# Last stage of a convolution/expert network kernel: engines take different groups of blocks, register loads come in fours, padding is split between two queues

### What does this kernel compute?

```python
def _L1_ffn_ref(x, gate_w, gate_b, w1, w2, w3):        # x: 8192 tokens x 64
    logits = jnp.einsum('bsd,de->bse', x, gate_w) + gate_b
    probs = jax.nn.softmax(logits, axis=-1)
    top_probs, top_idx = jax.lax.top_k(probs, 2)
    top_probs = top_probs / jnp.sum(top_probs, axis=-1, keepdims=True)
    dispatch = jnp.sum(jax.nn.one_hot(top_idx, n_experts, dtype=x.dtype) * top_probs[..., None], axis=-2)
    h1 = jnp.einsum('bsd,edh->bseh', x, w1)             # 16 experts, hidden size 128
    h2 = jnp.einsum('bsd,edh->bseh', x, w2)
    hidden = jax.nn.silu(h1) * h2
    expert_out = jnp.einsum('bseh,eho->bseo', hidden, w3)
    return jnp.einsum('bseo,bse->bso', expert_out, dispatch)
...
t = t + _L1_ffn_ref(_ln_t(t), ...)
```

### What does the change do?

On each engine the steps of a group are now spread over a loop of steps: in step s VectorE adds up group s-4, multiplies group s-3 and prepares group s; TensorE transposes s, does the products up of s-1 and the products down of s-2; ScalarE moves s and does the silu of s-1. The loop drains at the end of each half. The rows have six buffers in place of four, the weights four in place of two. SyncE and VectorE read the four registers of a group one after another before they use them. SyncE pads 8 of the first region's 16 experts, ScalarE the other 8 before the last stage, and ScalarE pads the second region four experts at a time in steps 3, 7, 11 and 15 of the first half. GpSimd's program is not changed.

```diff
-ROW_BUFFERS = 4
+ROW_BUFFERS = 6
+WEIGHT_BUFFERS = 4
...
-        def pad_all(sp, k):
-            for e in range(EXPERTS_D):
-                end = sp.value_load(ends[0:1, k, e:e + 1], min_val=0, max_val=EXPERTS_D * STRIDE - P)
-                sp.dma_start(regions[k][bass.ds(end, P), :], pad_rows[:]).then_inc(padded[k], 16)
+        def pad_ends(eng, k, experts):
+            for first in range(experts.start, experts.stop, GROUP):
+                ends_of = [eng.value_load(ends[0:1, k, e:e + 1], min_val=0, max_val=EXPERTS_D * STRIDE - P)
+                           for e in range(first, first + GROUP)]
+                for end in ends_of:
+                    eng.dma_start(regions[k][bass.ds(end, P), :], pad_rows[:]).then_inc(padded[k], 16)

         def e_sync(sp):
             sp.wait_ge(table_step, T_ENDS)
-            for k in range(2):
-                pad_all(sp, k)
+            pad_ends(sp, 0, range(0, EXPERTS_D // 2))
             sp.wait_ge(table_step, T_ALL)
             for g in range(STEPS_D):
...
+                firsts = [sp.value_load(tables[0:1, k, 0, first * GROUP + j:first * GROUP + j + 1], min_val=0,
+                                        max_val=EXPERTS_D * STRIDE) for j in range(blocks_in(g))]
...
-                for j in range(blocks_in(g)):
-                    block = first * GROUP + j
-                    row = sp.value_load(tables[0:1, k, 0, block:block + 1], min_val=0, max_val=EXPERTS_D * STRIDE)
-                    if j == 0:
-                        at_least(sp, row_sent[b], 16 * in_buffer(g))
+                at_least(sp, row_sent[b], 16 * in_buffer(g))
+                for j, row in enumerate(firsts):
                     sp.dma_start(row_in[:, b, j, :], regions[k][bass.ds(row, P), :]).then_inc(row_landed[b], 16)

+        def e_steps(half, behind, step):
+            g = step - behind
+            return [half * GROUPS + g] if 0 <= g < GROUPS else []
+        E_BEHIND = 4

         def e_vector(dve):
-            e_keep(dve, 0)
-            for g in range(STEPS_D):
-                if (g + 1) % GROUPS:
-                    e_keep(dve, g + 1)
...
+            def keep(g):
+                k, first, b, many = g // GROUPS, g % GROUPS * GROUP, g % ROW_BUFFERS, blocks_in(g)
+                experts = [dve.value_load(tables[0:1, k, 1, first + j:first + j + 1], min_val=0, max_val=EXPERTS_D - 1)
+                           for j in range(many)]
...
+                at_least(dve, e_down_ps, g - WEIGHT_BUFFERS + 1)
+                for j, e in enumerate(experts):
+                    last = nc.vector.tensor_copy(w_of[:, g % WEIGHT_BUFFERS, j:j + 1, :], d_all[:, bass.ds(e, 1), :])
...
+            for half in range(2):
+                for step in range(GROUPS + E_BEHIND):
+                    for g in e_steps(half, 4, step):
+                        gather_up(g)
+                    for g in e_steps(half, 3, step):
+                        product(g)
+                    for g in e_steps(half, 0, step):
+                        keep(g)

         def e_tensor(pe):
...
+            for half in range(2):
+                for step in range(GROUPS + E_BEHIND):
+                    for g in e_steps(half, 0, step):
...
+                    for g in e_steps(half, 1, step):
...
+                    for g in e_steps(half, 2, step):
...

         def e_scalar(act):
+            for half in range(2):
+                for step in range(GROUPS + E_BEHIND):
+                    if half == 0 and step % GROUP == 3 and step < EXPERTS_D:
+                        pad_ends(act, 1, range(step - 3, step + 1))
+                    for g in e_steps(half, 0, step):
...
+                    for g in e_steps(half, 1, step):
...
...
             c_scalar(act)
+            act.wait_ge(table_step, T_ENDS)
+            pad_ends(act, 0, range(EXPERTS_D // 2, EXPERTS_D))
             phase_gate(act, 2)
             e_scalar(act)
```

More of the change, by code:

```diff
@@ L214, in build @@
         (row_in, xn_in, w_of, xT_d, silu_d, hid_d) = region(
-            row_in=[P, ROW_BUFFERS, GROUP, RW], xn_in=[P, 2, GROUP, P], w_of=[P, 2, GROUP, WIDE_W], xT_d=[P, 2, GROUP * P],
+            row_in=[P, ROW_BUFFERS, GROUP, RW], xn_in=[P, 2, GROUP, P], w_of=[P, WEIGHT_BUFFERS, GROUP, WIDE_W], xT_d=[P, 2, GROUP * P],
             silu_d=[P, 2, GROUP * P], hid_d=[P, 2, GROUP * P])
@@ L1302, in e_sync @@
                         sp.wait_ge(row_sent[i], 16 * sent)
-                for j in range(blocks_in(g)):
-                    block = first * GROUP + j
-                    row = sp.value_load(tables[0:1, k, 0, block:block + 1], min_val=0, max_val=EXPERTS_D * STRIDE)
-                    if j == 0:
-                        at_least(sp, row_sent[b], 16 * in_buffer(g))
-                    sp.dma_start(row_in[:, b, j, :], regions[k][bass.ds(row, P), :]).then_inc(row_landed[b], 16)
[L1310 to L1323, removed]
@@ L1325, in e_vector @@
-        def e_vector(dve):
-            e_keep(dve, 0)
-            for g in range(STEPS_D):
-                if (g + 1) % GROUPS:
-                    e_keep(dve, g + 1)
-                k, b, two, many = g // GROUPS, g % ROW_BUFFERS, g % 2, blocks_in(g)
+                at_least(sp, row_sent[b], 16 * in_buffer(g))
+                for j, row in enumerate(firsts):
+                    sp.dma_start(row_in[:, b, j, :], regions[k][bass.ds(row, P), :]).then_inc(row_landed[b], 16)
+        def e_steps(half, behind, step):
+            g = step - behind
+            return [half * GROUPS + g] if 0 <= g < GROUPS else []
@@ new lines, in build, with product @@
+        E_BEHIND = 4
+        def e_vector(dve):
+            def keep(g):
+                k, first, b, many = g // GROUPS, g % GROUPS * GROUP, g % ROW_BUFFERS, blocks_in(g)
+                experts = [dve.value_load(tables[0:1, k, 1, first + j:first + j + 1], min_val=0, max_val=EXPERTS_D - 1)
+                           for j in range(many)]
+                dve.wait_ge(row_landed[b], 16 * (in_buffer(g) + many))
+                at_least(dve, e_T_ps, g - 1)
+                nc.vector.tensor_copy(xn_in[:, g % 2, 0:many].rearrange("p j (h c) -> p j h c", h=2),
+                                      row_in[:, b, 0:many, XN_AT:XN_AT + CH].unsqueeze(2).to_broadcast(
+                                          [P, many, 2, CH])).then_inc(e_kept, 1)
+                at_least(dve, e_down_ps, g - WEIGHT_BUFFERS + 1)
+                for j, e in enumerate(experts):
+                    last = nc.vector.tensor_copy(w_of[:, g % WEIGHT_BUFFERS, j:j + 1, :], d_all[:, bass.ds(e, 1), :])
+                last.then_inc(e_weights, 1)
+            def product(g):
+                two, many = g % 2, blocks_in(g)
@@ L1334, in e_vector, with gather_up @@
                                         ps[:, E_2 + two, 0:many * P], ALU.mult).then_inc(e_hid, 1)
+            def gather_up(g):
+                k, b, two = g // GROUPS, g % ROW_BUFFERS, g % 2
                 dve.wait_ge(e_down_ps, g + 1)
-                for j in range(many):
+                for j in range(blocks_in(g)):
                     x_part = row_in[:, b, j, 0:CH]
@@ L1341, in e_vector @@
                 last.then_inc(e_y, 1)
-                if g + 1 == GROUPS:
-                    e_keep(dve, g + 1)
-        def e_tensor(pe):
[L1346 to L1376, removed]
@@ L1378, in e_scalar @@
-        def e_scalar(act):
[L1379 to L1396, removed]
+            for half in range(2):
[6 more added lines that the diff above has]
+                        keep(g)
@@ new lines, in e_tensor @@
+        def e_tensor(pe):
+            for half in range(2):
+                for step in range(GROUPS + E_BEHIND):
+                    for g in e_steps(half, 0, step):
+                        two = g % 2
+                        pe.wait_ge(e_kept, g + 1)
+                        at_least(pe, e_T_moved, g - 1)
+                        for j in range(blocks_in(g)):
+                            last = nc.tensor.transpose(cols(ps[:, E_T + two, :], j), xn_in[:, two, j, :], ident[:])
+                        last.then_inc(e_T_ps, 1)
+                    for g in e_steps(half, 1, step):
+                        two, at = g % 2, g % WEIGHT_BUFFERS
+                        pe.wait_ge(e_T_moved, g + 1)
+                        pe.wait_ge(e_weights, g + 1)
+                        at_least(pe, e_hid, g - 1)
+                        for j in range(blocks_in(g)):
+                            for part_at, bank in enumerate((E_1, E_2)):
+                                of = slice(part_at * CH, (part_at + 1) * CH)
+                                last = nc.tensor.matmul(cols(ps[:, bank + two, :], j), w_of[of, at, j, 0:P],
+                                                        cols(xT_d[of, two, :], j), start=True, stop=True)
+                        last.then_inc(e_up_ps, 1)
+                    for g in e_steps(half, 2, step):
+                        two, at = g % 2, g % WEIGHT_BUFFERS
+                        pe.wait_ge(e_hid, g + 1)
```

(19 more changed lines are left out.)

### What does the profiler show before the change?

The page is one execution under the profiler, slowest core; times in us unless marked ns, Lnnn a source line. Parts: engine busy times, 40 slices in busy tenths (PEclk is TensorE's granted clock), DMA queues, the critical chain, the costliest instruction groups (busy, mean ns, idle before and its releaser), DMA issues.

```text
span 924.6 us, 13107 instructions
## 1 busy us (share of the span) xinstructions
PE 655.1 (71%) x3255; PEld 388.4 (42%) x3255; DVE 431.8 (47%) x1412; ACT 350.7 (38%) x673; POOL 392.5 (42%) x381
## 2 busy tenths in 40 slices
PE   4787789999999999978587452046666634666663
PEld 2565533433434434333354441045555534555552
DVE  5576564343343343537978853034343422444342
ACT  2777745665665565644453210011111101111110
POOL 4333422331432432423377774015555551555554
PEclk9999979999999999989769555555576555657565
DMA  3720040340440440400011112222222202222210
GB/s 87 135 44 1 1 95 13 82 95 8 87 93 3 91 90 7 92 0 1 0 36 35 42 41 73 61 52 68 67 71 73 69 24 50 52 53 60 54 51 6
DMA packets 68520, 47.65 MB, mean 52 GB/s; under 512 B 27543, under 2 KB 57197, under 8 KB 68464
## 3 DMA queue, kind: packets, MB, share of 16 engines
q1 hardware_dynamic: 60720, 36.15, 18.1%
q0 software_dynamic: 7104, 10.78, 3.6%
q10 hardware_dynamic: 640, 0.10, 0.1%
HBM read 33.41 MB, written 15.08 MB: 52 GB/s over the span
## 4 chain that ended last, share of the span: by engine, by line
PE 61%; DVE 15%; ACT 8%; issue 7%; SPq 4%; POOL 2%; DVEq 1%; DMA 1%; ACTq 1%; POOLq 0%
PE ps L697 13%; PE ps L708 11%; PE ps L1366 8%; PE ps L1372 6%; PE ps L1352 5%; PE ps L1017 4%; DVE hid_d L1333 3%; ACT silu_d L1393 2%; PE ps L472 2%; DVE xn_in L1315 2%; PE ps L450 2%; ACT prob L483 2%; SPq L1284 2%; DVE row_in L1338 2%; SPq L1285 1%
## 5 line engine op out<-in xcount | busy, mean ns | idle before, releaser
L763 ACT ACTIVATE hid<-ps,b_b 128x512 f32<-128x512 f32 x256 | 154.8, 688 | 81.6 <-PE ps L697 81.6
L932 POOL TENSOR_TENSOR acc<-acc,yw 128x512 f32<-128x512 f32 x48 | 61.2, 1275 | 179.4 <-DVE yw L886 179.4
L697 PE MATMUL ps<-xT,up_w 64*128 64x512 f32 x512 | 131.2, 623 | 0.8 <-ACT hid L763 0.4
L1406 POOL DMA_INDIRECT by_expert<-row_in x79 | 78.2, 990 | 109.4 <-DVE row_in L1338 91.1
L708 PE MATMUL ps<-hid,down_w 128*64 128x512 f32 x512 | 123.8, 605 | 0.0
L1383 ACT ACTIVATE xT_d<-ps 128x512 f32<-128x512 f32 (+1 forms) x40 | 23.7, 592 | 245.3 <-PE ps L1352 245.3
L1352 PE MATMUL ps<-ident,xn_in 128*128 128x128 f32 x158 | 44.1, 434 | 102.4 <-DVE xn_in L1315 102.4
L1409 POOL DMA_INDIRECT out<-row_in x79 | 78.5, 993 | 82.1 <-DVE row_in L1338 62.9
L1372 PE MATMUL ps<-w_of,hid_d 128*128 128x64 f32 x316 | 62.4, 361 | 56.3 <-DVE hid_d L1333 56.3
L1372 PEld LDWEIGHTS ps<-w_of,hid_d 128*128 128x128 f32 x316 | 55.8, 266 | 68.0 <-DVE hid_d L1333 68.0
L886 DVE SCALAR_TENSOR_TENSOR yw<-ps,b_b,wbs 128x512 f32<-128x512 f32 x48 | 36.0, 751 | 100.6 <-PE ps L708 99.5
(11 more groups left out here) (192 smaller groups left out, 1005.0 us busy)
## 6 DMA issues: line engine op xcount, KB each, us to landing
wbs<-routed SPq DMA_DIRECT2D x32, 512.0 KB, 7.4
row_in<-by_expert SPq DMA_DIRECT2D x158, 66.0 KB, 1.9
by_expert<-pad_rows SPq DMA_DIRECT2D x34, 66.0 KB, 1.6
x_sb<-in_x SPq DMA_DIRECT2D x32, 64.0 KB, 2.0
d_all<-in_L_ffn_w SPq DMA_DIRECT2D x3, 512.0 KB
by_expert<-row_in POOLq DMA_INDIRECT x79, 2.4
out<-row_in POOLq DMA_INDIRECT x79, 2.3
up_w<-in_L_ffn_W SPq DMA_DIRECT2D x2, 512.0 KB, 5.9
```

What stands on the lines that cost most here:

```text
L697: nc.tensor.matmul(ps[:, UP + u, :], up_w[part_of, blk, :], xT[part_of, b, c * CHUNK:(c + 1) * CHUNK], start=True, stop=True).then_inc(sel ...
L763: nc.scalar.activation(hid[:, s % 2, u, :], ps[:, UP + u, :], ACT.Gelu, bias=b_b1[:, blk:blk + 1]).then_inc(self.act_done, 1)
L932: nc.gpsimd.tensor_tensor(acc[:, c, :], acc[:, c, :], yw[:, s % 2, :], ALU.add).then_inc(self.acc_done, 1)
L1406: pool.indirect_dma_start(regions[1], which, row_in[:, b, j, :], None, bounds_check=EXPERTS_D * STRIDE - 1, oob_is_err=False).then_inc(row ...
```

### How fast was the old version?

| | |
|---|---|
| time, median of 3 | 972.34 us (939.42, 972.34, 987.42) |
| profiled execution | 926.66 us, its span 924.6 us |
| mean granted TensorE clock in it | 0.781 of full speed |
| busy share of the span | PE 71%, PEld 42%, DVE 47%, ACT 38%, POOL 42% |
| chain that ended last, by engine | PE 61%, DVE 15%, ACT 8%, issue 7%, SP queue 4% |
| last stage in the profile | from about 562 us to the end |

### What did the forecast say?

The prediction took latency to bound the last stage, afterwards the busiest engine. Loop 66 us plus padding 23 us gave 89 us, raised to 95 for a slower TensorE: 972 - 95, about 877 us, between 838 and 908.

### Faster or slower?

Faster: a run takes 10.8% less time than it did.

| | before | after |
|---|---|---|
| median of 5 | 957.14 us (931.37 to 987.42) | 832.78 us (831.0 to 858.95) |
| ratio | 1 | 0.8916, 95% interval 0.8886 to 0.8947 |
| profiled execution | 926.66 us, span 924.6 us | 858.95 us, span 856.9 us |

The kernel is faster by 10.8%. The ratio compares fast executions alone, since either kernel is slower as a whole in some of them, and the profiled execution of the changed kernel is such a slow one, late before any changed step ran: VectorE's copy of the experts' ends, which opens the last stage, starts at 591.5 us against 561.6 us. So the traces are compared by the last stage alone, from that copy to the end of the span: 363.0 us before, 265.4 us after.

A forecast was written before the change was run, and what follows sets the result against it.

The forecast's parts named there:

- What bounds the loop before and after: Last stage: latency bounds it before; after, the busiest engine, GpSimd at 5.1 us and TensorE at 5.2 us a group.
- The pace of a group: Last stage's loop: an estimated 5.4 us instead of about 7.1 us, so 106 us for a half's scatters, 33 us saved.
- the round of a row buffer through scatter and reload: Last stage's loop: loading, sending and reloading one of six row buffers must fit beside the busiest engine, within 5.4 us.
- The order of steps: Last stage's loop: every engine gets another group's work while one waits, saving 33 us a half, 66 us for both.
- The filling of a half: Start of a half, GpSimd idle 20.23 us: stays about as long, three more groups of rows against loads in fours.
- The padding: Before the first row loads: 8 pads on each of two queues let loads start near 575 us, saving 23 us.
- The total: Whole kernel: 89 us of savings, a little more for timed executions, 972 - 95, about 877 us.
- The 6 us added for a slower TensorE: Timed executions: slower than the profiled one; a slower TensorE weighs more before than after, so 95 us instead of 89.
- The strongest way to the other side: Last stage: lockstep at 7.1 us a group, extra steps cost 57 us, padding returns 23, about 1006 us; slower: 0.02.

### Why was the prediction right, and which steps missed?

**Main cause.** The kernel became faster because the last stage's loop now goes at GpSimd's pace and no longer at that of a chain through VectorE, TensorE and ScalarE, in which TensorE waited for VectorE 1.28 us before its transposes and 1.42 us before its products down. A half is one pass over 79 blocks of rows in 20 groups of up to four, and a group's blocks are scattered to memory by GpSimd. A half's 79 scatters took 139 to 141 us before and take 100 to 102 us after; in the second half they come 1.285 us apart, 76 of the 79 waiting only 0.30 us for issue. When half of the second half's scatters were left out of the changed kernel, its groups came every 4.35 us instead of 5.14, and GpSimd waited for VectorE in 17 of 20 groups: the four scatters were the limit. The two halves give 77.8 us, the earlier start 23.3 us, and three smaller stretches take 3.6 us back: 97.5 us, the 97.6 us of the last stage but for rounding.

**What bounds the loop before and after.** The prediction said that latency bound the old loop, and that after the change GpSimd (5.1 us a group) and TensorE (5.2 us) would be the busiest. Right for GpSimd. TensorE was no equal limit: its 5.16 us hold only at its lower clock level, where transposes, products up and products down took 1.11, 2.08 and 1.97 us; at the higher one they took 0.66, 1.16 and 1.10 us in the same trace, and the granted clock was 0.65 to 0.68 of full speed over a half.

**The pace of a group.** Here the term was mis-sized. The prediction took 5.4 us, with an allowance for the round of a row buffer through scatter and reload, and so 33 us saved in a half; the group took 5.14 us, and a half saved 38.7 and 39.1 us. (Its sum also counts one scatter of 1.28 us too many in a half, since the last group has three blocks.) With six buffers the round fits inside GpSimd's time. The worry was well placed all the same: with five buffers and nothing else changed, a group took 6.2 us and the last stage 36.6 us more.

**The order of steps is not the whole gain of the loop.** The changed kernel reads a group's four registers one after another ahead of the wait for its rows ("in fours"), where the kernel before reads each right before its use. The prediction gave the whole gain of the loop to the order of steps and saw in the loads in fours only earlier rows at the filling. That step failed. The last stage took, in us, with the padding on two queues and the larger buffers in all four:

| | register loads one at a time | in fours ahead of the wait |
|---|---|---|
| old order of steps (only VectorE's loads differ) | 336.2 | 411.0 |
| new order of steps (VectorE's and SyncE's) | 289.8 | 265.4 |

In the old order, loads in fours cost 74.8 us: VectorE went straight from summing one group to copying the next group's rows, and four loads between the two held the chain for 1.70 us a group. In the new order the loads in fours give 24.4 us, 17.1 us of it in the halves: VectorE has to wait for rows there anyway, at 39 of its 40 copies, so loads ahead of that wait are hidden. With one load before each weight copy a group's four copies took 2.5 us instead of 0.76 us, the product stood behind them, and TensorE's wait for it rose from 6.6 to 37.5 us. That this wait makes the 17.1 us is argued and not shown: SyncE's loads were put back with VectorE's, and the granted clock of the halves was lower too, 0.59 and 0.60 against 0.68 and 0.65. Of the 70.8 us between 336.2 and 265.4, the order with single loads gives 46.4 us (with SyncE's loads differing as well) and the loads in fours the other 24.4 us; with loads in fours throughout, the order makes 145.6 us.

**The register load itself.** The trace of the kernel before has 158 of them on VectorE's queue (duration in ns, minimum/median/maximum):

```profile
L1319 DVEq TENSOR_LOAD <-tables x158: 296/302/555, 604.2 to 903.4; - x158
```

Four of them in a row, with their register operations, held VectorE 1.70 us, 0.43 us each, and one at a time left gaps of 0.48 us: putting them together hardly shortens them, it only moves them. The Trainium skill ("DMA: Bandwidth & Descriptors", section "Latency and other measured facts") gives a floor of about 600 ns for such a load and says that the compiler unrolls by four to spread it; here the measured record of 0.30 us stands below that floor, and four in a row cost nearly four times one.

**The filling of a half.** The time from the first row load, or from the first half's last scatter, to a half's first scatter was to stay as long: the deeper loop needs three more groups of rows before the first sum, and loads in fours would bring them sooner. It is two more groups, since VectorE copied the rows of two groups ahead of its first sum before and copies those of four now. The filling became a little longer, by 0.7 us in the first half and 2.3 us at the turn. The four groups' rows were copied at 610.34, 613.72, 617.62 and 621.79 us, 3.4 to 4.2 us apart, against 4.4 us between the first two before. The loads in fours do shorten it: with single loads in the new order the two fillings took 4.3 and 3.1 us more. That came near to paying for the two groups and did not quite do it.

**The padding.** It was to save 23 us. The first row load came 13.6 us after the copy of the ends instead of 36.9, and with the padding alone put back the last stage took 22.3 us more. Rows cannot be read before the last scatter of the stage before has landed. The first row load came 27.8 us after the start of that scatter before, held back by the pads, and 4.5 us after it now.

**The total.** The ratio of 0.8916 puts the 972 us from which the prediction started at 867 us, beside the 877 us forecast. The savings were forecast as 89 us and measured as 97.5 us. The 6 us added for a slower TensorE, which was to weigh more before than after, were tested by no run, and that they brought the forecast nearer is luck. The measured median itself, 832.78 us, lies below the 838 us at which the stated range begins, because of the start: 972 us was the median of three executions from 939 to 987 us, while the traced one took 926.66 us, and 95 us less than that is 832 us. The strongest way to the other side, engines in lockstep at 7.1 us a group and 57 us of extra steps, did not show: the filling and draining cost 3.6 us.

**A reading of the scatters.** GpSimd's record of a scatter is 0.98 us long, yet the data land a median 2.3 to 2.4 us after its start, which is what the buffers have to cover. The Trainium skill ("Perfetto Trace Analysis", section "DMA Instruction — SWDGE (GPSIMD)") says that such a record ends when the last descriptor is written and not when the data have moved; the trace agrees in that the data land more than 1 us after the record's end.

### What carries over to other kernels?

When a loop is bound by a chain through engines, spreading the groups over the engines brings it to the busiest engine's pace, and that pace can be read beforehand as the record plus its issue time, times the count. Here the loop reached it only with six row buffers and with the register loads in fours. Count the buffers for the whole round, from load through all steps to the landing of the store. Place register loads ahead of a wait that the engine has anyway; ahead of work that others wait for, the same loads cost 74.8 us here, about as much as the changed loop gained.

### What was not expected of the hardware?

Four register loads ahead of a copy took 1.70 us of VectorE in the old order and slowed a group from 7.8 us in the timeline before to 9.6 us; in the new order they were hidden behind the row wait. TensorE's granted clock over a half was 0.68 and 0.65 after against 0.60 and 0.62 before, from the views by stretch (busy time of PE, PEld, DVE, ACT and POOL in us, then the clock):

```profile
617.00:759.00 142.00, 87.48 (x521) 72.86 (x520) 54.84 (x181) 21.88 (x37) 77.94 (x79) 0.60 0.23 62
```

```profile
624.00:727.00 103.00, 67.64 (x483) 57.56 (x481) 46.72 (x173) 20.47 (x35) 77.26 (x79) 0.68 0.36 94
```

The first is of before, the second of after, both of the first half. That the same work stands closer together does not explain the higher clock by itself: in the new order with single register loads, 110.6 and 109.0 us a half, it was 0.59 and 0.60, and what raised it is not shown. The windows hold 521 and 483 TensorE instructions because the deeper loop does more of its first groups' work ahead of the first scatter. Over the whole stage, with 1106 instructions in both, TensorE was busy 188.8 us before and 165.7 us after, which made it less of a limit than its rows of before say.
